# Two steps of the first LSTM stream between the last one-position cells

### What does this kernel compute?

```python
h = relu(einsum('ts,bsh->bth', adj, x @ Wg0 + bg0))
h = relu(einsum('ts,bsh->bth', adj, h @ Wg1 + bg1))
for p in range(1, 5):
    nw = Tv // p
    wins = h[:, :nw * p, :].reshape(Bv * nw, p, Hd)
    last = _lstm_last(Wih[p - 1], Whh[p - 1], bih[p - 1], bhh[p - 1], wins)   # gates i, f, g, o
    h = h.at[:, arange(nw) * p + (p - 1), :].set(last)
x = layernorm(x + h)
x = layernorm(x + second_graph_layer(x))     # with two batch norms
```

### Which lines change?

The first stream's steps (0, 0) and (0, 1) are issued before the last two one-position groups, n = 14 and n = 15: on TensorE the order becomes (0, 0), cell 14, (0, 1), cell 15, then the rest. From there the first stream stays one step ahead of the second until step 21 (k = FIRST_P4 + 4); the number of steps and the work of each is as before. The groups 14 and 15 both use half 1 of the gate and cell buffers, since half 0 is the first stream's. ScalarE and VectorE get the matching order written out, with the three gates of a group split in places.

```diff
+AHEAD = ((0, 0), (0, 1))
+
 def turns():
-    for k in range(NSTEP):
+    yield from AHEAD
+    for k in range(2, NSTEP):
         yield 0, k
-        if k < FIRST_P4 - 1 or k > FIRST_P4 + 4:
-            yield 1, k
-        elif k >= FIRST_P4:
-            yield 1, k - 1
-        if k == FIRST_P4 + 4:
+        if k <= FIRST_P4 + 4:
+            yield 1, k - 1 if k > 3 else k - 2
+        if k == 3:
+            yield 1, 2
+        if k >= FIRST_P4 + 4:
             yield 1, k
...
+        def one_buf(n):
+            return n % 2 if n < G - 2 else 1
...
# TensorE
                 graph_round(r)
-            one_step(G - 2)
-            one_step(G - 1)
             pe.wait_ge(lw_ready, 7)
...
-            for s, k in TURNS:
+            for n, step in zip((G - 2, G - 1), AHEAD):
+                window_step(*step)
+                one_step(n)
+            for s, k in TURNS[len(AHEAD):]:
                 window_step(s, k)
...
# ScalarE
-            def one_gates(n):
+            def one_gates(n, gates=range(3)):
                 if n >= 2:
-                    act.wait_ge(one.h_full, n - 1)
+                    act.wait_ge(one.h_full, n - 1 if n < G - 2 else n)
...
-            for n in (G - 2, G - 1):
-                one_gates(n)
-                one_tanh(n)
...
+            window_gates(0, 0, 0, 1)
+            one_tanh(G - 3)
+            window_gates(0, 0, 1)
+            one_gates(G - 2, (0,))
+            window_tanh(0, 0)
+            one_gates(G - 2, (1, 2))
+            one_tanh(G - 2)
+            window_gates(0, 1)
+            one_gates(G - 1, (0,))
+            window_tanh(0, 1)
+            one_gates(G - 1, (1, 2))
+            window_gates(0, 2, 0, 1)
+            one_tanh(G - 1)
...
# VectorE
-            for n in range(G - 3, G):
-                in_turn(n, [])
...
+            one_cell(G - 3)
+            one_full(G - 3)
+            one_hi(G - 3)
+            step_cell(0, 0)
+            one_lo(G - 3)
+            step_full(0, 0)
+            one_cell(G - 2)
+            step_parts(0, 0)
+            one_full(G - 2)
+            one_hi(G - 2)
+            one_lo(G - 2)
+            step_cell(0, 1)
+            step_full(0, 1)
+            one_cell(G - 1)
+            step_parts(0, 1)
+            one_full(G - 1)
+            one_hi(G - 1)
+            one_lo(G - 1)
```

More of the change, by code:

```diff
@@ L662, in _ @@
             gbuf = {SIG_I: gi, SIG_F: gf, TANH_G: gg, SIG_O: go}
-            def one_gates(n):
+            def one_gates(n, gates=range(3)):
                 if n >= 2:
-                    act.wait_ge(one.h_full, n - 1)
-                for k, g in enumerate(FIRST_GATES):
-                    m = 3 * n + k
+                    act.wait_ge(one.h_full, n - 1 if n < G - 2 else n)
+                for k in gates:
+                    m, g = 3 * n + k, FIRST_GATES[k]
                     act.wait_ge(one.gate_done, m + 1)
-                    gate(gbuf[g][:, n % 2, :], bank[4 + m % 4][:, :], 1, g, one.gate_read)
+                    gate(gbuf[g][:, one_buf(n), :], bank[4 + m % 4][:, :], 1, g, one.gate_read)
             def one_tanh(n):
                 act.wait_ge(one.cell_ready, n + 1)
-                nc.scalar.activation(gg[:, n % 2, :], cell[:, n % 2, :], ACT.Tanh).then_inc(one.tanh_ready, 1)
+                nc.scalar.activation(gg[:, one_buf(n), :], cell[:, one_buf(n), :],
+                                     ACT.Tanh).then_inc(one.tanh_ready, 1)
             def graph_round(r):
@@ L695, in graph_round, with window_gates @@
                 one_gates(r * Q + 1)
-                one_tanh(r * Q + 1)
-            for r in range(ITERS):
-                graph_round(r)
-            for n in (G - 2, G - 1):
-                one_gates(n)
-                one_tanh(n)
-            def window_gates(s, k):
+                if r < ITERS - 1:
+                    one_tanh(r * Q + 1)
+            def window_gates(s, k, first=0, end=4):
                 w = win[s]
@@ L708, in window_gates @@
                 if k == 0:
-                    act.wait_ge(one.h_full, G)
+                    act.wait_ge(one.h_full, G if s else G - 3)
                 elif j == 0:
                     act.wait_ge(w.h_full, k)
-                for c, g in enumerate(gates_of(j)):
+                for c, g in tuple(enumerate(gates_of(j)))[first:end]:
                     act.wait_ge(w.gate_done, gates_before(s, k) + c + 1)
@@ L749, in normalise @@
                 last.then_inc(x1_act, 1)
-            for s, k in TURNS:
-                window_gates(s, k)
+            for r in range(ITERS):
+                graph_round(r)
+            window_gates(0, 0, 0, 1)
[11 more added lines that the diff above has]
+            one_tanh(G - 1)
+            for s, k in TURNS[len(AHEAD):]:
+                window_gates(s, k, (s, k) == (0, 2))
                 if (s, k) == (1, NSTEP - 1):
@@ L928, in one_cell @@
             def one_cell(n):
-                dve.wait_ge(one.gate_read, 3 * (n + 1))
-                V.tensor_tensor(cell[:, n % 2, :], gi[:, n % 2, :], gg[:, n % 2, :],
+                dve.wait_ge(one.gate_read, 3 * (n + 1) if n < G - 3 else 3 * n + 2)
+                V.tensor_tensor(cell[:, one_buf(n), :], gi[:, one_buf(n), :], gg[:, one_buf(n), :],
                                 ALU.mult).then_inc(one.cell_ready, 1)
             def one_full(n):
+                dve.wait_ge(one.gate_read, 3 * (n + 1))
                 dve.wait_ge(one.tanh_ready, n + 1)
-                V.tensor_tensor(group_at(hT, n), by_batch(go[:, n % 2, :]), by_batch(gg[:, n % 2, :]),
+                V.tensor_tensor(group_at(hT, n), by_batch(go[:, one_buf(n), :]), by_batch(gg[:, one_buf(n), :]),
                                 ALU.mult).then_inc(one.h_full, 1)
```

### What does the profiler show before the change?

How to read it: one execution, slowest core, us unless ns; L and a number is a source line. 1 busy time by engine, 2 the same in 40 slices (tenths; PEclk the granted TensorE clock), 3 DMA queues, 4 the chain that set the end, 5 groups by cost and what they waited for, 6 DMA issues and landing times.

```text
span 424.9 us, 5771 instructions
## 1 busy us (share of the span) xinstructions
PE 408.4 (96%) x2082; PEld 327.9 (77%) x2082; DVE 328.0 (77%) x728; ACT 296.4 (70%) x540; POOL 34.3 (8%) x45
## 2 busy tenths in 40 slices
PE   8999999998999999999999999999999999899982
PEld 8999998986778878999999788778767665344782
DVE  5587767677787787777786788888779797597995
ACT  2466756677677768676777555575989988794686
POOL 1830000000000000000000000000000000580400
PEclk9999999999999999999999999999999999999998
DMA  8330300007200000000000000000000000000046
GB/s 292 143 100 1 97 4 2 2 0 310 86 0 0 2 1 2 0 0 2 0 2 0 0 2 0 0 2 0 2 0 0 3 0 2 0 0 0 2 159 236
DMA packets 5932, 15.45 MB, mean 36 GB/s; under 512 B 785, under 2 KB 1297, under 8 KB 5521
## 3 DMA queue, kind: packets, MB, share of 16 engines
q1 hardware_dynamic: 5616, 14.83, 9.5%
q10 hardware_dynamic: 288, 0.26, 0.2%
HBM read 10.90 MB, written 4.19 MB: 36 GB/s over the span
## 4 chain that ended last, share of the span: by engine, by line
PE 61%; DVE 21%; ACT 13%; issue 2%; DMA 1%; DVEq 0%; ACTq 0%
PE bank L404 12%; PE bank L408 12%; PE bank L405 12%; PE bank L414 10%; PE bank L605 7%; PE bank L548 6%; PE bank L529 3%; ACT x L842 2%; ACT gg L720 2%; DVE lnst L1211 2%; DVE hbuf L1015 2%; DVE cell L1002 2%; DVE x_res L1036 2%; DVE gi L1000 2%; ACT x L746 1%
## 5 line engine op out<-in xcount | busy, mean ns | idle before, releaser
L404 PE MATMUL bank<-h_hi,lw_lo 128*128 128x512 f32 (+1 forms) x182 | 70.8, 389 | 1.1 <-ACT go L659 0.7
L405 PE MATMUL bank<-h_hi,lw_hi 128*128 128x512 f32 (+1 forms) x182 | 70.7, 388 | 0.0
L408 PE MATMUL bank<-h_lo,lw_hi 128*128 128x512 f32 (+1 forms) x182 | 70.6, 388 | 0.0
L720 ACT ACTIVATE gg<-cell 128x512 f32<-128x512 f32 (+1 forms) x50 | 30.6, 613 | 54.7 <-DVE cell L1002 42.0
L659 ACT ACTIVATE gi<-bank,lbias 128x512 f32<-128x512 f32 (+1 forms) x66 | 44.0, 667 | 8.7 <-PE bank L408 6.3
L404 PE MATMUL bank<-hs_hi,lw_lo 128*128 128x512 f32 (+1 forms) x128 | 49.6, 388 | 0.2 <-DVE hs_hi L1028 0.2
L408 PE MATMUL bank<-hs_lo,lw_hi 128*128 128x512 f32 (+1 forms) x128 | 49.1, 384 | 0.0
L405 PE MATMUL bank<-hs_hi,lw_hi 128*128 128x512 f32 (+1 forms) x128 | 48.9, 382 | 0.0
L659 ACT ACTIVATE go<-bank,lbias 128x512 f32<-128x512 f32 (+1 forms) x66 | 44.6, 675 | 0.0
L659 ACT ACTIVATE gg<-bank,lbias 128x512 f32<-128x512 f32 (+1 forms) x66 | 44.3, 671 | 0.0
L404 PEld LDWEIGHTS bank<-h_hi,lw_lo 128*128 128x128 f32 x182 | 34.2, 188 | 8.5 <-issue 1.1
(11 more groups left out here) (132 smaller groups left out, 793.8 us busy)
## 6 DMA issues: line engine op xcount, KB each, us to landing
x_res<-xs_dram SPq DMA_DIRECT2D x2, 2048.0 KB, 9.6
out_dram<-x SPq DMA_DIRECT2D x16, 256.0 KB, 2.0
xt_in<-xT_dram SPq DMA_DIRECT2D x15, 256.0 KB, 3.8
lw_raw<-lw_dram SPq DMA_DIRECT2D x1, 1536.0 KB, 8.2
mats<-mats_dram SPq DMA_DIRECT2D x1, 384.0 KB, 5.3
lw_raw<-lw_dram SPq DMA_DIRECT2D x1, 256.0 KB, 5.0
xt_in<-xT_dram ACTq DMA_DIRECT2D x1, 192.0 KB, 3.8
mats<-mats_dram SPq DMA_DIRECT2D x1, 192.0 KB, 3.6
```

The lines of the kernel that those rows point to most:

```text
L404: nc.tensor.matmul(out, lw_lo[:, wk, cols], hi, start=start, stop=False)
L405: nc.tensor.matmul(out, lw_hi[:, wk, cols], hi, start=False, stop=False)
L408: return nc.tensor.matmul(out, lw_hi[:, wk, cols], lo, start=False, stop=stop)
L720: nc.scalar.activation(gg[:, s, 0:n], cell[:, s, 0:n], ACT.Tanh).then_inc(w.tanh_ready, 1)
```

### What were the times without the change?

| what | value |
|---|---|
| time, median of 3 runs | 427.33 us (426.98 to 427.43) |
| profiled execution | 426.75 us, span 424.9 us |
| TensorE (PE) busy | 408.4 us, 96% |
| VectorE (DVE) busy | 328.0 us, 77% |
| ScalarE (ACT) busy | 296.4 us, 70% |
| chain that ended last | PE 61%, DVE 21%, ACT 13% |
| mean granted clock of TensorE | 0.996 |

### What happened to the run time?

The kernel now needs 0.52% less time.

The changed kernel took 425.00 us (median of 6 runs, 424.69 to 426.07), the one before 427.38 us beside it (6 runs). The ratio is 0.9948, with a 95% interval of 0.9937 to 0.9960: faster by 0.52%, about 2.2 us by the ratio and 2.4 us by the medians. The forecast was 425.5 us.

The account below looks back on a forecast made before the run. TensorE was taken to set the pace, but with holes at the last one-position cells: about 2.1 us lost there, less 0.3 us taken back, gives a gain of 1.8 us and 425.5 us, range 424.7 to 426.8.

Parts of the forecast that it names:

- The chain: At the last one-position cells, gates, cell, tanh and full state run serially, 3.2 us a cell; TensorE feeds one in 2.1.
- the bound: From 120 to 200 us TensorE is busy for all 80.00 us, so the time is the sum of the products.
- The size of the holes: From 94 to 106 us four products wait, 1.50 us idle plus 0.15 us each: about 2.1 us lost.
- The loss in the new order: High and low parts of (0, 0) and (0, 2) arrive within some 0.2 us of when wanted: 0.3 us taken back.
- The lead: In the three-position windows, only a short three-gate step separates one stream's long steps; about half a microsecond of slack.
- The strongest way to a slower kernel: Slack in the three-position windows is missing, six places stall by 0.5 us each, ending at 428.5 us; slower 0.07.

### Why was the prediction right, and where its terms were off?

The main cause of the measured gain (427.38 to 425.00 us, ratio 0.9948, some 2.2 us) is that TensorE, which sets the pace, no longer waits at the last one-position cells; the second is that the first stream's lead takes away small delays later. Each was measured alone. With the interleaving kept and the lead taken away behind step (1, 3), the kernel took 426.02 us, and the stretch from cell 13 to step (1, 3) was 40.44 us against 41.94 us before. With the lead alone and all cells first, it took 426.06 us; that stretch was 41.93 us, unchanged, and the next, up to step (1, 16), 95.74 us against 96.52 us. So in the changed kernel 1.4 to 1.5 us comes from the cells, and 0.8 us is what the lead gives against the kernel before. The two don't simply add up: with the cells interleaved and the lead taken away, the second stretch took 96.89 us, 0.37 us more than before, so the interleaving alone brought 1.1 us between the marks, and the lead on top of it another 1.1 us. The times of the whole kernel, 426.02 and 426.06 us, can't tell which of the two is worth more; the marks in the traces do. Behind step (1, 16) all six traces take 196.2 to 196.4 us to the end, so what is won stays won.

**The chain: right; the bound: nearly.** The prediction said that TensorE is continuous behind 106 us, and that ahead of it a serial chain of ScalarE and VectorE (3.2 us a cell, against 2.1 us of products) starves it. After the change the waits of that chain shrank from 0.81 and 0.70 us to 0.15 to 0.27 us, because the tanh and cell of step (0, 0) fill the gaps of cell 14, and TensorE began 68 matmuls from 92 to 108 us with no idle time, where it had begun 56; at 0.23 to 0.24 us each the 12 more are the 2.8 us of the next paragraph. "Continuous" was too strong: in the kernel before TensorE shows no idle time from 107 us up to step (1, 16), but had 0.8 us of hidden delays, told below, and behind it it is busy for only 182.84 of 196.24 us. The gain stands at the end because that last part takes as long as before, 196.24 and 196.28 us.

**The size of the holes: too small.** I took 2.1 us for four waits, 1.50 us idle and 0.15 us each for the restart. By the starts of the products they cost about 2.8 us: 0.50 in cell 15, 0.92 at step (1, 0), 1.41 at step (0, 1). What I missed lies in (0, 1): its product on the low part waited too, which shows as 0.39 us to the start before it where 0.23 is normal, but not as idle time, since a matmul is drawn 0.40 us long. And after each wait the second product starts about 0.33 us after the first, 0.10 us late.

**The loss in the new order: too small.** I gave 0.3 us back, for parts of (0, 0) and (0, 2) that come late. Those two places cost a little more than that, 0.17 us in step (0, 1) and 0.35 us in step (0, 3). The largest I had not named: step (1, 3), 0.77 us too long. The order puts steps (1, 1) and (1, 2) of one stream behind each other so that the second stream catches up. The chain of waits of the changed kernel there, in order of time (start, us, what):

```profile
122.41 0.69 DVE cell L1023
123.10 0.35 DVE h_hi L1049
...
123.47 0.35 DVE h_lo L1051
...
124.08 0.69 DVE hT L1036
...
124.80 0.69 ACT gi L670
125.49 0.59 ACT gg L670
...
126.10 0.69 DVE cell L1016
...
127.77 0.70 DVE hbuf L1036
...
128.49 0.44 DVE hs_hi L1049
...
128.97 0.50 PE bank L414
```

The gates of (1, 2) use the buffers of (1, 1), so ScalarE reads them only when the full state of (1, 1) is made, at 124.80 us, 1.03 us after it could have gone on. From there two gates, a cell, a tanh, a full state and a high part follow in series, and TensorE gets that high part 0.25 us late, and the low part later still. With VectorE's work on the parts of (1, 1) moved out of this chain, the excess fell only from 0.77 to 0.56 us and the time stayed at 425.04 us. That ScalarE's wait for the full state makes the rest is read from the chain; no run took it away alone.

**The lead: its gain was left out.** The prediction treated it as a risk only, with half a microsecond of slack in the three-position windows, and put its gain at nothing. No step in those windows is over 0.06 us too long after the change. And before, there had been delays of two kinds, counted against the same steps with the lead. One is waits: 0.38 us in step (0, 9) and 0.11 us in (0, 15). The other is the slower beat of the products, without any wait: 0.10 us in (0, 10), 0.09 us in (1, 10) and 0.03 to 0.04 us in each of four steps beside them. The first products of (0, 10) and of the step behind it, in the kernel before:

```profile
175.01 0.37 PE L404 MATMUL bank<-h_hi,lw_lo 128*128 128x448 f32 x1
...
179.97 0.37 PE L404 MATMUL bank<-h_hi,lw_lo 128*128 128x448 f32 x1
```

With the lead alone:

```profile
169.76 0.37 PE L403 MATMUL bank<-h_hi,lw_lo 128*128 128x448 f32 x1
...
174.62 0.37 PE L403 MATMUL bank<-h_hi,lw_lo 128*128 128x448 f32 x1
```

The same 24 products take 4.96 us in the one and 4.86 us in the other. The lead took both kinds away; why the beat went with it is open. I had read the row of 80.00 us busy in 80.00 us as "no holes". It can't show them: a slower beat leaves no idle time, and neither do short waits, since a matmul of 448 columns is drawn 0.36 us long and the next normally starts after 0.20 us, so a delay of up to 0.16 us is covered.

What the lead changes is what stands ahead of the state products of (0, 9). As the order of the kernel before has it, two three-gate steps, (0, 8) and (1, 8), follow the long step (1, 7), and TensorE has only a short step and the input products of (0, 9) before it needs the state of (0, 8). With the lead a long step, (1, 7), lies between. A short step between is not too little by itself: with the lead the same 9 + 12 products stand between (0, 9) and the state products of (0, 10), and nothing waits. But (0, 8) is short too, so TensorE makes its first gate (its three products end at 161.95 us by start plus length) while ScalarE still has the gates and the tanh of (1, 7) to do; it reads that gate at 163.42 us, 1.5 us later. This is read from the trace of the kernel before; no run changed it alone.

The sum came out near (1.8 us forecast, 2.2 us measured) because the errors pull apart: 0.7 us more in the holes and 0.8 us from the lead, against 1.0 us more in new stalls. It is partly luck, then, that the time fell so near to the forecast.

The strongest way to a slower kernel, six stalls of 0.5 us in the three-position windows, did not happen at any of the places.

### What carries over to other kernels?

Where the engine that sets the pace is starved by a serial chain of two others, a second independent chain laid into it fills both; look for work of the next stage whose inputs are already there. Sum holes by the spacing of starts, against the spacing of undisturbed neighbours, and not by idle time or busy shares: overlapping instructions hide delays up to their overlap. And when two streams alternate, compare what stands between a step and the next of the same stream in each order: in this kernel a short step was enough behind a long one, and not where two short steps followed each other; two steps of one stream in a row, sharing buffers, made a chain of their own in one place of two.

### What did the runs show that was not expected?

**A start that varies.** The same changed kernel began cell 13 at 91.38 us in one run and 90.70 us in another. In the late one the LSTM weights, which GpSimd splits, came later: it began the second of the seven splits at 13.55 us instead of 13.02 us, and was still at the last at 24.3 us, when VectorE wanted to write the first full state. Timeline of VectorE and GpSimd, the late run:

```profile
24.29 1.27 POOL L377 TENSOR_TENSOR lw_lo<-lw_raw,lw_hi 128x512 fp32r<-128x512 f32 x1
...
24.50 1.60 DVE L959 TENSOR_TENSOR hT<-go,gg 128x512 f32<-128x512 f32 x1 [0.17 <-ACT gg L685]
```

The other run:

```profile
23.31 1.60 POOL L377 TENSOR_TENSOR lw_lo<-lw_raw,lw_hi 128x512 fp32r<-128x512 f32 x1
...
24.54 0.92 DVE L959 TENSOR_TENSOR hT<-go,gg 128x512 f32<-128x512 f32 x1 [0.17 <-ACT gg L685]
```

VectorE's instruction, 0.69 us elsewhere, took 1.60 us beside a GpSimd instruction of 1.27 us, and 0.92 us where that one ended sooner. By start plus length it ended at 26.10 us, 0.54 us after GpSimd's 25.56 us, in the first run, and at 25.46 us, 0.55 us after 24.91 us, in the second. The Trainium skill, SBUF — State Buffer, section "Who interferes with whom", says that a VectorE instruction with two SBUF inputs contends with a GpSimd instruction that reads SBUF, and that the lock is exclusive. Both traces fit that: VectorE's instruction finishes 0.54 and 0.55 us behind GpSimd's, however long it stood. That this is less than the 0.69 us which it takes alone, neither the page nor these runs explain. That this overlap makes the whole 0.7 us between the two runs was not tried alone.

**Catching up is cheap in one place and not in another.** The pair (1, 3), (1, 4) in the run without the lead caused no stall behind it, with the long step (0, 5) following; the pair (1, 1), (1, 2), with the short step (0, 4) following, cost 0.77 us in step (1, 3). That the step that follows makes the difference was not tried alone.
